# Edge sums added before the end rows are copied, end rows stored by fives in the second layer, and the last stage taken tile by tile

**Profiler page.** The page is one execution under the profiler, slowest core; times in us unless marked ns, Lnnn a source line. Parts: engine busy times, 40 slices in busy tenths (PEclk is TensorE's granted clock), DMA queues, the critical chain, the costliest instruction groups (busy, mean ns, idle before and its releaser), DMA issues. The chain is left out here.

```text
span 2261.6 us, 34499 instructions
## 1 busy us (share of the span) xinstructions
PE 1614.8 (71%) x7665; PEld 1007.8 (45%) x7665; DVE 1725.6 (76%) x3844; ACT 1240.1 (55%) x4389; POOL 1394.6 (62%) x1476
## 2 busy tenths in 40 slices
PE   0575777778777777289999993477777767774576
PEld 0343555555555555144444441254554544442454
DVE  4887999999999999465454433688888978886475
ACT  0231577778787788023233220188888979884222
POOL 0245777777777771577777673677777767650344
PEclk9996788999999998579999997589889989997788
DMA  4536999999999994625453434798999898984501
GB/s 112 154 109 182 203 221 200 233 214 201 238 208 209 225 215 76 165 61 151 139 153 89 130 112 141 196 239 233 216 204 198 221 215 231 206 174 97 124 23 35
DMA packets 195150, 381.94 MB, mean 169 GB/s; under 512 B 54749, under 2 KB 112750, under 8 KB 191578
## 3 DMA queue, kind: packets, MB, share of 16 engines
q0 software_dynamic: 83936, 233.00, 45.1%
q1 hardware_dynamic: 107096, 142.90, 24.3%
q10 hardware_dynamic: 3924, 3.84, 0.8%
HBM read 311.73 MB, written 68.67 MB: 168 GB/s over the span
## 5 line engine op out<-in xcount | busy, mean ns | idle before, releaser
L1212 POOL DMA_INDIRECT g_kv<-kv,idx x880 | 872.9, 992 | 359.9 <-issue 241.9
L1274 ACT ACTIVATE g_kv<-g_kv,g_W 128x64 f32<-128x64 f32 x3408 | 864.5, 334 | 111.6 <-DVE g_W L1499 101.8
L1366 PE MATMUL g_psA<-g_kv,g_hota 128*127 128x257 f32 x1760 | 516.5, 420 | 89.5 <-ACT g_kv L1274 41.4
L1325 PE MATMUL g_psQ<-Qs,g_hot 125*128 x2640 | 421.3, 300 | 145.0 <-DVE g_kv L1421 109.9
L145 POOL DMA_INDIRECT moved<-word_cols,to_cols x392 | 391.0, 998 | 140.2 <-issue 132.7
L1366 PEld LDWEIGHTS g_psA<-g_kv,g_hota 128*127 128x127 f32 x1760 | 326.9, 207 | 169.1 <-DVE g_hota L1438 91.1
L1325 PEld LDWEIGHTS g_psQ<-Qs,g_hot 125*128 125x128 bf16 x2640 | 248.9, 104 | 274.3 <-issue 212.5
L1421 DVE TENSOR_TENSOR g_kv<-g_kv,g_psQ 128x512 f32<-128x512 f32 x440 | 298.6, 679 | 33.7 <-DMA g_kv<-kv,idx 30.8
L1426 DVE TENSOR_REDUCE g_S<-g_kv 128x8 f32<-128x512 f32 x440 | 298.5, 678 | 1.1
L1447 DVE TENSOR_TENSOR acc<-acc,g_psA 127x257 f32 x440 | 182.3, 414 | 74.9 <-ACT g_ends L1293 64.0
L2027 PE MATMUL t_psM<-n_W,t_hm 128*125 128x384 f32 x600 | 235.0, 516 | 0.0
(11 more groups left out here) (341 smaller groups left out, 1742.3 us busy)
## 6 DMA issues: line engine op xcount, KB each, us to landing
g_meta<-meta SPq DMA_DIRECT2D x330, 128.0 KB
kv<-acc SPq DMA_DIRECT2D x13, 1344.0 KB
kv<-Qs SPq DMA_DIRECT2D x12, 1344.0 KB
g_kv<-kv,idx POOLq DMA_INDIRECT x880
sums<-g_ends SPq DMA_DIRECT2D x440, 2.0 KB
moved<-word_cols,to_cols POOLq DMA_INDIRECT x392
kv<-p_qkv SPq DMA_DIRECT2D x25, 224.0 KB
joint<-y_zero SPq DMA_DIRECT2D x1, 2810.9 KB
```

Of the source, the lines that this page charges most:

```text
L1212: nc.gpsimd.indirect_dma_start(out=kv[:, j % KVRING, f, 0:2 * D], out_offset=None, in_=table[0:rows_in, :], in_offset=bass.IndirectOffsetO ...
L1274: ins = nc.scalar.activation(rows, rows, ACT.Copy, scale=W[:, (j // G) % 2, f, h, j % G:j % G + 1])
L1325: ins = nc.tensor.matmul(psQ[j % 2][:, f * D:(f + 1) * D], hot[0:P, (j // 2) % HOTP, j % 2, f * 128:f * 128 + 128], Q2[:, bass.ds(t * (3 * ...
L1366: ins = nc.tensor.matmul(psA[j % SUMS][0:PE_ROWS, 0:SUMW], hota[:, j % HOTA, f, :], kv[:, j % KVRING, f, D:D + SUMW], start=(f == 0), stop ...
```

**Timings so far.**

| what | value |
|---|---|
| median of 3 runs | 2255.96 us (2254.72 to 2263.26) |
| the profiled execution's own time, its span | 2263.4 us, 2261.6 us |
| TensorE busy / VectorE / ScalarE / GpSimd | 1614.8 / 1725.6 / 1240.1 / 1394.6 us |
| first end-row copy of the first pass, last of the second | at 247.6 and 2062.0 us |
| the last stage's first scaled sum (L2475) | at 2116.69 us |
| VectorE's wait for end-row copies at its add (L1447), whole run | 64.0 us |
| GpSimd's wait for the sum (L1366) at its gathers (L1212), whole run | 85.1 us |
| VectorE, busy tenths in 40 slices | 4887999999999999465454433688888978886475 |
| DMA, busy tenths in 40 slices | 4536999999999994625453434798999898984501 |

**Task.**

```
# each layer: attention over the edges of a node (layer 1: for each of 6 edge types by itself)
ex   = exp(score - segment_max(score)[seg]);  w = ex / segment_sum(ex)[seg]
agg  = segment_sum(w[:, :, None] * value_of_edge, seg)        # the edge pass
# end of layer 1
t     = agg summed over the edge types that are present / their number
trans = typed_linear(t, Wa, ba)                               # one of 3 weights, by node type
alpha = sigmoid(skip)[node_type]
out   = trans * alpha + h * (1 - alpha)
normed = layernorm(out) * ln_g[node_type] + ln_b[node_type]
x     = x + where(node has a message, normed, h)
```

**Patch.** In both passes the lags of the add and of the end-row copy change places: the add is one slot behind the sum and waits for the sum itself, the copy is one slot behind the add and waits for the add, and TensorE's reuse of the PSUM tile waits for the copy. In the second pass the ring of end rows has twenty rows in four groups of five, stored by one transfer each; in the first pass it stays at four rows, stored one by one. The last stage runs in slots of one tile: in a slot TensorE turns tile s and multiplies tile s-1, VectorE does the output and moments of s-2 and the norm of s-3, GpSimd scales s-3, VectorE finishes s-4; each tile is stored by itself. TensorE reads the one-hot types where they lie, without GpSimd's copies. The statistics that were one instruction for five tiles (square root, reciprocal) are now one for each tile.

```diff
@@ -1106,15 +1106,16 @@
 CHAIN = G - 1 + SCORE
 WEIGH = CHAIN + 4
 SUM = WEIGH + 1
-END = WEIGH + 2
-ACC = WEIGH + 3
-SLOTS_ALL = STEPS + ACC + 1
+ACC = WEIGH + 2
+END = WEIGH + 3
+SLOTS_ALL = STEPS + END + 1
...
-ENDR = 4
+ENDS_GROUP = (1, 5)
+ENDS_SLOTS = 4
...
+        per, slots = ENDS_GROUP[layer], ENDS_SLOTS
+        ENDR = per * slots
...
-        ends_stored = [sem(f"ends_stored{u}") for u in range(ENDR)]
+        ends_stored = [sem(f"ends_stored{u}") for u in range(slots)]
...
                 j = at_slot(k, END)
-                if j is not None:
+                if j is not None and j % per == per - 1:
+                    u = (j // per) % slots
                     sp.wait_ge(ends_ready, j + 1)
-                    sp.dma_start(g.sums[j], ends[P:P + 2, j % ENDR, :]).then_inc(ends_stored[j % ENDR], 16)
-            for u in range(ENDR):
+                    sp.dma_start(g.sums[j - per + 1:j + 1].rearrange("k e w -> e k w"),
+                                 ends[P:P + 2, u * per:(u + 1) * per, :]).then_inc(ends_stored[u], 16)
+            for u in range(slots):
                 sp.wait_ge(ends_stored[u], 16 * (STEPS // ENDR))
             for u in range(2):
...
                 if j is not None:
-                    act.wait_ge(sum_ready, j + 1)
-                    if j >= ENDR:
-                        act.wait_ge(ends_stored[j % ENDR], 16 * (j // ENDR))
+                    act.wait_ge(added, j + 1)
+                    if j >= ENDR and j % per == 0:
+                        act.wait_ge(ends_stored[(j // per) % slots], 16 * (j // ENDR))
                     nc.scalar.copy(ends[96:PE_ROWS, j % ENDR, :], psA[j % SUMS][96:PE_ROWS, 0:SUMW]).then_inc(ends_ready, 1)
 
...
                         pe.wait_ge(weighted_late, j - DRAIN + 1)
                     if j >= SUMS:
-                        pe.wait_ge(added, j - SUMS + 1)
+                        pe.wait_ge(ends_ready, j - SUMS + 1)
                     for f in range(2):
...
                                         ALU.is_equal).then_inc(hota_ready, 1)
 
             def add_up(j, base):
-                dve.wait_ge(ends_ready, j + 1)
+                dve.wait_ge(sum_ready, j + 1)
...
-        types = sb("types", [TROWS, 2, NU, P], BF)
...
+        AHEAD = 7
+        SLOTS1 = NT + 4
...
+            for a in range(NT):
+                sp.wait_ge(result_ready, a + 1)
                 for r in ROWS:
+                    sp.dma_start(outt[r, a:a + 1, :], z[r, a % NU:a % NU + 1, :]).then_inc(stored[a % NU], 16)
...
         def _(pool):
...
+            def scale(a):
+                pool.wait_ge(norm_ready, a + 1)
+                pool.wait_ge(gb_moved, a + 1)
+                if a >= NU:
+                    pool.wait_ge(stored[a % NU], 32 * (a // NU))
+                nc.gpsimd.tensor_tensor(z[:, a % NU, :], norm[:, a % NU, :], gbs[:, a % GB, 0:D], ALU.mult) \
+                    .then_inc(scaled, 1)
+                pool.wait_ge(scaled, a + 1)
+                nc.gpsimd.tensor_tensor(z[:, a % NU, :], z[:, a % NU, :], gbs[:, a % GB, D:2 * D], ALU.add) \
+                    .then_inc(z_ready, 1)
+            for a in range(AHEAD):
+                join(a)
+            for s in range(SLOTS1):
+                if is_tile(s + AHEAD):
+                    join(s + AHEAD)
+                if is_tile(s - 3):
+                    scale(s - 3)
         @block.scalar
         def _(act):
...
+            def move_factors(a):
+                act.wait_ge(gb_in_psum, a + 1)
+                if a >= GB:
+                    act.wait_ge(z_ready, a - GB + 1)
+                nc.scalar.copy(gbs[:, a % GB, :], psG[a % 2][0:P, :]).then_inc(gb_moved, 1)
+            def deviation(a):
+                act.wait_ge(var_ready, a + 1)
+                if a >= NU:
+                    act.wait_ge(rstd_ready, a - NU + 1)
+                nc.scalar.activation(std[:, a % NU:a % NU + 1], mv[:, a % NU, 1:2], ACT.Sqrt, bias=g.eps[0:P, :]) \
+                    .then_inc(std_ready, 1)
...
+            aggregate(0)
             act.wait_ge(scalars_ready, 1)
+            keep_part(0)
+            for s in range(SLOTS1):
+                if is_tile(s + 1):
+                    aggregate(s + 1)
+                    keep_part(s + 1)
+                if is_tile(s - 2):
+                    move_factors(s - 2)
+                    deviation(s - 2)
         @block.tensor
         def _(pe):
+            def turn_input(a):
+                pe.wait_ge(agg_ready, a + 1)
+                if a >= 2:
+                    pe.wait_ge(am_ready, a - 1)
+                for c in range(KC):
+                    ins = nc.tensor.transpose(psT[a % 2][:, c * P:(c + 1) * P], agg[:, a % NU, c * 128:(c + 1) * 128],
+                                              g.eye(P))
+                ins.then_inc(aggT_in_psum, 1)
+            def norm_factors(a):
+                if a >= 2:
+                    pe.wait_ge(gb_moved, a - 1)
+                nc.tensor.matmul(psG[a % 2][0:P, :], ty.hot[:, a * P:(a + 1) * P], parts[:, D:3 * D],
+                                 start=True, stop=True).then_inc(gb_in_psum, 1)
+            def transform(a):
+                if a >= 2:
+                    pe.wait_ge(y_ready, a - 1)
+                nc.tensor.matmul(psO[a % 2][0:P, 0:D], ty.hot[:, a * P:(a + 1) * P], parts[:, 0:D],
+                                 start=True, stop=False)
+                pe.wait_ge(am_ready, a + 1)
+                for n in range(NTY):
+                    for c in range(KC):
+                        ins = nc.tensor.matmul(psO[a % 2][0:P, 0:D], am[:, a % NU, n, c * P:(c + 1) * P], Wt[:, c, n, :],
+                                               start=False, stop=(n == NTY - 1 and c == KC - 1))
+                ins.then_inc(out_in_psum, 1)
...
+            for s in range(SLOTS1):
+                if is_tile(s):
+                    turn_input(s)
+                if is_tile(s - 1):
+                    if s == 1:
+                        pe.wait_ge(w_loaded, 16 * NTY)
+                    norm_factors(s - 1)
+                    transform(s - 1)
         @block.vector
         def _(dve):
...
+            def output(a):
+                dve.wait_ge(out_in_psum, a + 1)
+                dve.wait_ge(hk_ready, a + 1)
+                if a >= NU:
+                    dve.wait_ge(norm_ready, a - NU + 1)
+                nc.vector.scalar_tensor_tensor(y[:, a % NU, :], psO[a % 2][0:P, 0:D], alpha[:, a:a + 1], hk[:, a % NU, :],
+                                               ALU.mult, ALU.add).then_inc(y_ready, 1)
...
+            def normalise(a):
+                dve.wait_ge(std_ready, a + 1)
+                nc.vector.reciprocal(rstd[:, a % NU:a % NU + 1], std[:, a % NU:a % NU + 1]).then_inc(rstd_ready, 1)
+                dve.wait_ge(rstd_ready, a + 1)
+                if a >= NU:
+                    dve.wait_ge(z_ready, a - NU + 1)
+                nc.vector.tensor_scalar(norm[:, a % NU, :], y[:, a % NU, :], mv[:, a % NU, 0:1], rstd[:, a % NU:a % NU + 1],
+                                        ALU.subtract, ALU.mult).then_inc(norm_ready, 1)
...
+            def finish(a):
+                dve.wait_ge(z_ready, a + 1)
+                dve.wait_ge(hx_ready, a + 1)
+                nc.vector.scalar_tensor_tensor(z[:, a % NU, :], z[:, a % NU, :], has[:, a:a + 1], hx[:, a % NU, :],
                                                ALU.mult, ALU.add).then_inc(result_ready, 1)
             counts(0)
+            dve.wait_ge(alpha_in_psum, 1)
+            s0.done(nc.vector.tensor_copy(alpha[:, :], psA[0:P, 0:NT]))
+            nc.vector.tensor_scalar(keep[:, :], alpha[:, :], -1.0, 1.0, ALU.mult, ALU.add).then_inc(scalars_ready, 1)
+            for s in range(SLOTS1):
+                if is_tile(s - 2):
+                    output(s - 2)
+                if is_tile(s):
+                    mask(s)
+                if is_tile(s - 2):
+                    moments(s - 2)
+                if is_tile(s - 3):
+                    normalise(s - 3)
+                if is_tile(s - 2):
+                    variance(s - 2)
+                if is_tile(s - 3):
+                    residual(s - 3)
+                if is_tile(s - 4):
+                    finish(s - 4)
+                if s % NU == 3 and s // NU + 1 < NIT:
+                    counts(s // NU + 1)
```

More of the change, by code:

```diff
@@ L2351, in layer1_output_phase @@
                       for n in range(3)]
-        gbs = free[0:P, n_am + 3 * NU * D:n_am + 3 * NU * D + 4 * D].rearrange("p (s d) -> p s d", s=2)
-        stats = sb("stats", [P, NU, 6], FP)
+        GB = 4
+        gbs = sb("gbs", [P, GB, 2 * D], FP)
+        stats = sb("stats", [P, 2, 6], FP)
         mv = sb("mv", [P, NU, 2], FP)
@@ L2369, in layer1_output_phase @@
         scalars_ready = sem("scalars_ready")
-        types_ready = [sem(f"types_ready{n}") for n in range(2)]
         agg_ready = sem("agg_ready")
@@ L2387, in layer1_output_phase @@
         result_ready = sem("result_ready")
-        stored = sem("stored")
```

(184 more changed lines are left out.)

**Effect.** Faster: a run takes 2.9% less time than it did.

| | before | after |
|---|---|---|
| median of 3 runs | 2255.96 us | 2192.9 us (2192.79 to 2193.76) |
| ratio, 95% interval | | 0.9713 [0.9681, 0.9745] |
| span of the profiled execution | 2261.6 us | 2191.9 us |

What follows compares the result with a forecast made beforehand. It took VectorE to bound the first pass, GpSimd to be the second pass's next limit and TensorE to bound the last stage: 2256 - 38 - 22 = 2196 us, put at 2202 for handover losses, range 2172 to 2238 us.

Steps and rivals of the forecast that it cites:

- a chain of three waits: Second pass, 350 us stretch: ScalarE waits 25.6 us for the store, VectorE 36.8 for the copy, GpSimd 33.3 for its ring.
- the second pass, forecast -38: Second pass: a ring of twenty end rows removes two thirds of GpSimd's wait of some 55 us, a gain of 38 us.
- the first pass: First pass: bound by VectorE, whose work stays the same, so a change of 0.
- The forecast's way to a slower kernel: Second pass: the add waits 0.1 us for TensorE in each of 440 steps; 2278 us; slower by over 0.5%: chance 0.04.
- the last stage, forecast -22: Last stage: by single tiles TensorE runs nearly through, 123 us instead of 145, so 22 us less.
- The 13 us: Last stage: time for TensorE's run through the tiles to fill and empty, about 13 us.
- the 6 us allowed for losses at the handovers: Last stage: VectorE, ScalarE and GpSimd hand over with every tile; for losses there the sum of 2196 us became 2202.
- The 110 us: Last stage: TensorE's four lines, 78.8 + 11.9 + 11.7 + 7.6 us, taken as its busy time.

**Why the prediction came out right, and which terms were off.**

**The main cause.** The kernel became 63 us faster (2255.96 to 2192.9 us) for two reasons that do not depend on each other. The larger is the last stage, which no longer lets TensorE stand between groups of five tiles and no longer finishes five tiles together at the end: with only this stage changed the kernel took 2214.5 against 2258.9 us in the same comparison, and the stage 105.5 instead of 144.9 us. The other is the second pass, where the store of the end rows no longer stops ScalarE: with the ring of twenty end rows, stored by fives, and the new last stage, but with the old order of copy before add, the pass took 620.9 us, against 636.8 to 644.5 us with a ring of four.

**Right: the store is the main cause in the second pass, and not the place of the add.** The forecast rested on a chain of three waits: ScalarE for the store, VectorE for ScalarE's copy, GpSimd for the freed ring. It put about 60 us of VectorE's wait for the copy into the second pass and a few into the first; they were 54.4 and 9.7 us. With add and copy swapped but the ring of four kept, the profiled pass took 641.3 us. VectorE's wait for the copy (54.4 us) turned into one of 37.5 us for TensorE, behind the same store, and its waits for gathers rose to 49.1 us: together 86.6 us, against 85.2 before. Cutting an engine out of a chain did not shorten it, because the buffer of three PSUM tiles for the sums ties the same engines together one step on: TensorE, which needs a free tile, now waited 110.5 us for ScalarE's copy. By the medians this kernel was still 7 us faster than the one with neither swap nor ring (2207.2 to 2214.5 us), so the swap may be worth a few us by itself; with the ring in place it added nothing beyond the intervals (0.9718 without it, 0.9713 with it).

**Mis-sized: the second pass, forecast -38, measured -19 to -27 us.** The step was to scale GpSimd's wait for the ring, 33.3 us in a stretch of 350 us, to 55 us for the pass, and to count two thirds of it. The whole pass had 47.5 us of it. After the change 20.4 us remained, in 44 short waits, so that a little over half went. In another execution of the old edge passes the wait was 39.8 us, and 19 us went. That GpSimd is the next limit was right. It spends 437 us in gathers and 120 us between them, 557 us in all, in both kernels, and with the wait of 20.4 us this fills the 577 us from its first gather to its last. VectorE won 45 us at its add and gave 28 back waiting for gathers. With gathers of half the bytes the stretch was still 576.8 us in the one execution measured, so the bytes are not what bounds it. That fewer gathers would shorten it follows from the sum, but no run tried it. The Trainium skill ("Perfetto Trace Analysis", DMA Optimizations) says that if the bottleneck is the generation of descriptors, seen as an issuing engine that looks busy while the transfers do not, balancing the transfers over several issuing engines may help. Here the transfers looked busy as well, with a DMA share of 0.94, and only the run with half the bytes told the two apart; no run tried another issuing engine.

**Nearly right: the first pass.** Forecast 0, measured -2.5 us. Over all profiles the pass took 708.8 to 709.5 us with the add before the copy and 711.5 to 714.7 us with the old order, so some 4 us were there to gain. VectorE waited only 1.6 us in 400 for ScalarE's copy there. The store stops ScalarE in this pass as well, 17.7 us in 400 after the change, and it costs nothing that shows, because VectorE bounds the pass. The forecast's way to a slower kernel, 0.1 us of new wait for TensorE in every step, did not come: the add waits 0.5 us in 400 us of the first pass, and 9.6 us in the 220 steps of the second.

**Mis-sized: the last stage, forecast -22, measured -39 us.** The step was the time left for TensorE: the busy times of its four lines added up to 110 us, plus 13 us to fill and empty, 123 us. The 13 us, given without a working, were right (13.1 us idle), so the 6 us allowed for losses at the handovers were not needed. The 110 us were not right: the lines overlap, and in one window TensorE was busy for 101.2 us, not 110. And it is busy for only 92.9 us after the change, mostly because less of its work runs at the lower clock: 25.0 us of the 101.2 at a granted clock of 0.50 before (the lower of its two levels, 1.2 GHz), 11.3 us of the 92.9 after. If half of that time is lost, the difference is 6.8 of the 8.3 us; this is an estimate from these figures. The chain of waits before shows it; the first product of a group after the stand, and the next ones of that group (start us, us, what):

```profile
2149.70 0.52 ACT f_agg L2475
...
2150.26 0.68 PE f_psT L2521 x2
2150.94 0.61 PE f_psG L2531
...
2151.77 4.36 PE f_psO L2544 x12
...
2156.34 0.35 PE f_psG L2531
...
2156.80 2.79 PE f_psO L2544 x12
...
2160.27 2.79 PE f_psO L2544 x12
...
2163.73 2.80 PE f_psO L2544 x12
```

After a stand the turn takes 0.68 us, the norm factors 0.61 us and the twelve matmuls 4.36 us. A tile later the factors take 0.35 us and the twelve 2.79 us. The granted clock was 0.64 of 2.4 GHz in the 4.36 us and 1.00 in the 2.79 us: TensorE had stood for 5.9 us, the clock fell to 1.2 GHz in that stand, and the group's first products began at that level. Three of the five groups began so, after stands of 5.9, 7.2 and 7.3 us (4.36, 4.42 and 4.39 us). The stage as a whole had a granted clock of 0.83 before and of 0.90 after. The chain of the changed kernel, in the middle of its run of tiles:

```profile
2098.22 0.22 PE f_psT L2500 x2
2098.44 0.35 PE f_psG L2508
2098.79 0.11 PE f_psO L2514
2098.90 2.78 PE f_psO L2519 x12
2101.68 0.22 PE f_psT L2500 x2
```

A tile takes 0.22 + 0.35 + 0.11 + 2.78 = 3.46 us without a gap, and 25 of them 86.5 us. That number could have been read before: inside a group the products of the old kernel already followed each other by 3.46 us (2160.27, then 2163.73). With the 13 us it gives 99.5 us, against 106.0 measured. The other floor of the stage, VectorE's 93 us of work, could be read there too. The Trainium skill ("TensorE: Matmul & The Clock Gate", HAM oscillation) describes a loop in which each round's wait for data lets the clock fall, so that every round starts slow and the cost is paid in each round; there the wait is for transfers, here it is for the other engines. The trace agrees, with 4.36 against 2.79 us. By where it went, the 39 us are 2.2 before the first product (5.5 to 3.3 us), 24.5 from the start of the first product to the start of the last product's last matmul (116.4 to 91.9 us), and 12.2 behind that (23.0 to 10.8 us), where five tiles used to be normed, scaled and stored together and now only the last is.

The two errors, 11 to 19 us too much in the second pass and 17 us too little in the last stage, cancelled, and that is why 2202 us was forecast (2196 us by the sum) and 2193 us measured. Both mechanisms were right, apart from the clock, which the forecast left out; that the total came so close is luck.

GpSimd's copies of the type rows, also gone from the last stage, were a small part at most: without them, and with the groups of five kept, the stage took 142.8 instead of 144.9 us, and the kernel 2254.3 instead of 2258.9 us by the medians.

**What to carry to other kernels.**

A transfer that an engine waits for in the middle of a loop is taken off the path by a ring deep enough for its longest landing: here stores landed up to 14.7 us after their issue, and a ring of four steps covered about 11 us. Where that engine's results gate others through a shared buffer, changing the order of the readers alone did little. Of a wait that is removed, count only what the next limit leaves: here GpSimd's issue time, read as busy plus the gaps between its instructions. For a stage that is to run through on one engine, take the cadence of a tile from the chain of waits, where the engine already runs without a gap, and not the sum of its lines' busy times (here 3.46 us a tile, 86.5 us, against 110); then see that no other engine has more work than that (here VectorE, with 93 us).

**What the runs showed of the hardware that was not expected.**

A DMA share of 0.94 was no limit in the second pass. With little more than half the bytes (127 instead of 227 GB/s) it was 0.70, and the 440 gathers took 576.8 us instead of 576.9. GpSimd's gather of 128 rows had a median of 947 ns with rows of 1 KB and 946 ns with rows of 2 KB, and some 0.3 us passed between two (120.3 us in 395 gaps).

Stores of one step's end rows (2 KB) and of five steps' (10 KB) landed equally late in the second pass, after 6.1 and 5.9 us in the median and after 14.7 and 12.4 us at the longest.
